# Cross-attention and ternary feed-forward on eight cores: front by projection chunk, value projections behind the first maxima, later slots for the second matrix's sums

**Profile.** How to read it: one execution, slowest core, us unless ns; L and a number is a source line. 1 busy time by engine, 2 the same in 40 slices (tenths; PEclk the granted TensorE clock), 3 DMA queues, 4 the chain that set the end, 5 groups by cost and what they waited for, 6 DMA issues and landing times.

```text
span 138.7 us, 2092 instructions; the slowest of 8 cores (134.1 to 138.7 us)
## 1 busy us (share of the span) xinstructions
PE 117.6 (85%) x707; PEld 57.3 (41%) x707; DVE 105.3 (76%) x211; ACT 92.5 (67%) x132; POOL 68.9 (50%) x78
## 2 busy tenths in 40 slices
PE   6982799999958799997299999997998697989990
PEld 2432557666724224342034343443543243335440
DVE  3518759798897998777434989799999886999902
ACT  3771311283599999992867999876879806877340
POOL 4006600367727440079999352079999441139800
PEclk9999559999999999999856999999999779999999
DMA  3999889469997999609992428421200000000011
GB/s 41 269 297 317 301 110 185 102 162 299 270 246 285 257 281 276 164 7 333 250 358 81 120 77 270 156 75 47 76 0 5 0 0 2 0 0 2 0 76 76
DMA packets 11995, 20.36 MB, mean 147 GB/s; under 512 B 1432, under 2 KB 9240, under 8 KB 10960
## 3 DMA queue, kind: packets, MB, share of 16 engines
q1 hardware_dynamic: 11984, 20.23, 53.0%
HBM read 13.90 MB, written 1.31 MB: 110 GB/s over the span
## 4 chain that ended last, share of the span: by engine, by line
DVE 29%; PE 27%; SPq 19%; DMA 13%; issue 5%; ACT 3%; POOL 2%; POOLq 0%
SPq L264 9%; SPq L271 8%; DMA x_in<-in_x 6%; DMA w_raw<-in_w 5%; PE ps_o L490 4%; PE ps_b L474 4%; DVE sums_t L959 4%; DVE neg_max L917 4%; PE ps_a L436 4%; DVE tern L950 3%; DMA q_t<-w_raw 3%; PE ps_b L390 3%; PE ps_a L577 2%; PE ps_a L527 2%; SPq L293 2%
## 5 line engine op out<-in xcount | busy, mean ns | idle before, releaser
L917 DVE TENSOR_REDUCE neg_max<-ps_a 128x1 f32<-128x512 f32 x64 | 41.0, 685 | 12.0 <-PE ps_a L436 11.8
L747 ACT ACTIVATE weights<-ps_b 128x1024 f32<-128x1024 f32 x32 | 32.1, 1022 | 2.3 <-PE ps_b L474 1.8
L1134 POOL TENSOR_SCALAR w_raw<-w_raw,w_scale 128x1024 f32<-128x1024 f32 x16 | 19.2, 1198 | 14.7 <-DVE w_scale L943 14.7
L490 PE MATMUL ps_o<-weights,v 128*32 128x256 f32 x256 | 21.0, 405 | 3.8 <-ACT weights L747 3.6
L436 PE MATMUL ps_a<-k_t,q_t 96*128 96x512 bf16 x64 | 22.0, 400 | 1.6 <-DVE neg_max L917 0.5
L474 PE MATMUL ps_b<-q_t,k_t 104*128 104x256 bf16 x128 | 20.5, 287 | 2.0 <-ACT q_t L729 1.9
L1144 POOL TENSOR_SCALAR tern<-w_raw 128x1024 bf16<-128x1024 f32 x16 | 16.9, 1055 | 1.8 <-POOL w_raw L1134 0.7
L474 PEld LDWEIGHTS ps_b<-q_t,k_t 104*128 104x128 bf16 x128 | 11.5, 101 | 12.8 <-issue 8.3
L436 PEld LDWEIGHTS ps_a<-k_t,q_t 96*128 96x128 bf16 x64 | 6.0, 100 | 12.9 <-DVE neg_max L917 9.7
L390 PE MATMUL ps_b<-tern 128*128 128x256 f32 x32 | 9.9, 447 | 0.8 <-ACT tern L703 0.8
L1119 POOL TENSOR_TENSOR w_raw<-w_raw 128x768 f32<-128x768 f32 x3 | 5.4, 1808 | 10.1 <-DVE w_raw L888 10.1
(11 more groups left out here) (142 smaller groups left out, 184.2 us busy)
## 6 DMA issues: line engine op xcount, KB each, us to landing
w_raw<-in_w SPq DMA_DIRECT2D x7, 1024.0 KB, 8.7
k_t<-w_raw SPq DMA_DIRECT2D x24, 128.0 KB, 4.8
q_t<-w_raw SPq DMA_DIRECT2D x24, 64.0 KB, 4.3
tern<-in_wq SPq DMA_DIRECT2D x1, 1024.0 KB, 10.5
w_raw<-in_w SPq DMA_DIRECT2D x2, 512.0 KB, 5.9
out_dram<-o_sb SPq DMA_DIRECT2D x6, 128.0 KB, 3.1
wout<-in_wout SPq DMA_DIRECT2D x1, 768.0 KB, 4.7
tern<-in_wk SPq DMA_DIRECT2D x1, 512.0 KB, 5.0
```

Source lines behind the costliest of these rows:

```text
L490: mm = pe.matmul(ps_o[bass.ts(h, 32), 0:QUERIES], columns[:, at:at + 2 * HD], weights[:, kt, bass.ts(h, QUERIES)], start=(kt == 0), stop=( ...
L747: act.activation(weights[:, kt, :], ps_b[kt % 2][:, :], ACT.Exp, scale=SCALE).then_inc(exp_done, 1)
L917: dve.tensor_reduce(neg_max[:, g, n:n + 1], ps_a[k % 2][:, :], AX.X, ALU.max, negate=True).then_inc(a_taken, 1)
L1134: pool.tensor_scalar(piece, piece, w_scale[:, m:m + 1], ROUND, ALU.mult, ALU.add).then_inc(w_rounded, 1)
```

**Timings so far.**

| | before |
|---|---|
| time, median of 2 runs | 141.19 us (141.04 to 141.34) |
| profiled execution, its own time | 140.69 us |
| its span on the slowest core (core 5) | 138.7 us |
| spans of the 8 cores | 134.1 to 138.7 us |
| PE busy | 117.6 us (85%) |
| DVE busy | 105.3 us (76%) |
| ACT busy | 92.5 us (67%) |
| POOL busy | 68.9 us (50%) |
| DMA moved | 20.36 MB, 147 GB/s mean |
| chain that ended last, by engine | DVE 29%, PE 27%, SyncE's queue 19%, DMA 13% |

**Reference program.**

```python
def layer(x, ctx, pos):                              # x (4, 512, 512), ctx (4, 512, 256), pos (4, 512, 2)
    h = layernorm(x)
    q = rope((h @ Wq).heads(32, 16), pos)            # 32 heads of 16
    k, v = split(ctx @ Wkv)
    k = rope(k.heads(32, 16), pos)
    w = softmax(q @ k.T / sqrt(16))                  # per head, 512 keys
    x = x + (w @ v) @ Wout + bout
    h = rms_norm(layernorm(x), gamma)
    h = gelu(bit_linear(h, w1))                      # 512 -> 2048
    return x + bit_linear(h, w2)                     # 2048 -> 512

def bit_linear(x, w):
    # activations rounded to 8-bit integers by each row's largest magnitude,
    # weights to -1, 0, 1 by the mean of |w| over the whole matrix
    return round_rows(x) @ round_ternary(w).T
```

**Modification.**

- Loads: x comes right after the positions, as one transfer; the weights of K and Q come by chunk (chunks 0 and 1 one at a time, then V's weights, then chunks 2 and 3); the first matrix comes in eight pieces of 1024 columns instead of five; the copy of the selector rows to the other groups is cut in two and issued later.
- TensorE: the value projections leave the front; tile 0 is made just ahead of group 0's maxima, tile 1 behind them, tiles 2 and 3 between the first `logits_b` tiles. The maxima of group 1 are spread among these.
- VectorE: the rotation of K's chunk 3 goes behind group 0's maxima; the lower parts of chunk 0's queries are made by GpSimd (`first_queries`).
- ScalarE: three pieces of the first matrix are summed ahead of the first exponential and five in slots 0 to 4 (before: five ahead, three in slots 1 to 3); the second matrix's eight pieces are summed in slots 9 to 11, 13 to 15, 17 and 18 (before: 5, 6, 9, 10, 13, 14, 17, 18). The first selector row block is written as pairs of bf16 in one float32.
- The total of the first sums is taken two maxima later in group 1.

`load_w(1, 1)` and later loads of the second matrix wait for the same chunks as before.

```diff
-W_LOADS = (0, 2048, 4096, 5120, 6144, 8192), (0, 2048, 4096, 6144, 8192)
+W_LOADS = tuple(range(0, 8193, 1024)), (0, 2048, 4096, 6144, 8192)
...
-SUM1_SLOTS, SUM2_SLOTS = (1, 2, 3), (5, 6, 9, 10, 13, 14, 17, 18)
+SUM1_SLOTS, SUM2_SLOTS = (0, 1, 2, 3, 4), (9, 10, 11, 13, 14, 15, 17, 18)
...
+        wq = early.take(CH, CH, P)
+        wk = early.take(CH, CCH, P)
...
+        table_room.at = KT * GH * QUERIES - 2 * SPAN
+        trig_t = table_room.take(2, SPAN)
...
+                def load_projections(first, end):
+                    for to, name, landed in ((wk, "wk", wk_landed), (wq, "wq", wq_landed)):
+                        sp.dma_start(to[:, first:end, :, :], A[name][first:end].rearrange("c p i m -> p c i m")).then_inc(landed[first], 16)
+
+                def copy_selectors(half):
+
+                    first, end = ((1, GROUPS // 2), (GROUPS // 2, GROUPS))[half]
+                    sp.wait_ge(first_selector, 1)
+                    sp.dma_start(k_t[ROWS:ROWS + MROWS, first:end, :, :].rearrange("p s h k -> p s (h k)"),
+                                 k_t[ROWS:ROWS + MROWS, 0, :, :].rearrange("p h k -> p (h k)").unsqueeze(1).broadcast_to([MROWS, end - first, GH * KEYS])
+                                 ).then_inc(selectors[half], 16)
...
                 sp.dma_start(pos, A["pos"]).then_inc(pos_landed, 16)
-                sp.dma_start(wk, A["wk"]).then_inc(wk_landed, 16)
+                sp.dma_start(x_in[:, :, :], A["x"]).then_inc(x_landed, 16)
                 sp.dma_start(ctx_t, A["ctx_t"]).then_inc(ctx_landed, 16)
-                for n in range(QT):
-                    sp.dma_start(x_in[:, n, :], A["x"][n]).then_inc(x_landed[n], 16)
-                sp.dma_start(wq, A["wq"]).then_inc(wq_landed, 16)
+                for c in range(2):
+                    load_projections(c, c + 1)
                 sp.dma_start(wv, A["wv"]).then_inc(wv_landed, 16)
-                load_w(0, 0)
-
-                sp.wait_ge(first_selector, 1)
-                sp.dma_start(k_t[ROWS:ROWS + MROWS, 1:SLOTS, :, :].rearrange("p s h k -> p s (h k)"),
-                             k_t[ROWS:ROWS + MROWS, 0, :, :].rearrange("p h k -> p (h k)").unsqueeze(1).broadcast_to([MROWS, SLOTS - 1, GH * KEYS])
-                             ).then_inc(selectors, 16)
-
+                load_projections(2, CH)
+                for piece in range(2):
+                    load_w(0, piece)
                 for k in range(2):
                     for part in range(PARTS):
                         move_first(k, part)
-                load_w(0, 1)
+                for piece in (2, 3):
+                    load_w(0, piece)
                 move_part(1, 0)
-                load_w(0, 2)
+                load_w(0, 4)
                 move_part(1, 1)
-                load_w(0, 3)
+                load_w(0, 5)
                 move_part(1, 2)
-                load_w(0, 4)
+                copy_selectors(0)
+                load_w(0, 6)
                 move_part(2, 0)
+                load_w(0, 7)
                 move_part(2, 1)
                 load_w(1, 0)
                 move_part(2, 2)
+                copy_selectors(1)
                 for part in range(PARTS):
                     move_part(3, part)
                 for c in (2, 3):
...
-                    if kt >= 2:
-                        pe.wait_ge(v_copied, kt - 1)
+                    if kt >= 2 and halves[0] == 0:
+                        pe.wait_ge(v_copied, kt)
...
-                        pe.wait_ge(v_copied, KT - 1)
+                        pe.wait_ge(v_copied, 1)
...
-                project_v(0)
                 project_k(2)
                 project_q(2)
                 project_k(3)
-                project_v(1)
-                project_v(2, (0,))
-
+                project_v(0)
                 logits_a(0, 0)
                 logits_a(0, 1)
                 for n in range(2, A_TILES):
                     if n < 6:
                         project_q(3, (n - 2,))
-                    if n == 6:
-                        project_v(2, (1,))
                     logits_a(0, n)
+                project_v(1)
+                turn_max(0)
+                logits_a(1, 0)
+                logits_a(1, 1)
+                logits_b(0, 0)
+                project_v(2)
+                logits_a(1, 2)
+                logits_a(1, 3)
+                logits_b(0, 1)
                 project_v(3)
-                turn_max(0)
-                for n in range(A_TILES):
-                    logits_a(1, n)
-                    if n in (1, 3, 5):
-                        logits_b(0, n // 2)
+                logits_a(1, 4)
+                logits_a(1, 5)
+                logits_b(0, 2)
+                logits_a(1, 6)
+                logits_a(1, 7)
                 for g in range(GROUPS):
...
-                    if g == 0 and kt == 0:
+                    if g == 0 and kt == 2:
...
-                act.activation(k_t[ROWS:P, 0, :, :], selector[ROWS:P, :].unsqueeze(2).broadcast_to([P - ROWS, GH, KEYS]), ACT.Copy).then_inc(first_selector, 1)
+                pairs = k_t[ROWS:P, 0, :, :].rearrange("p h t -> p (h t)").bitcast(F32).rearrange("p (h t) -> p h t", h=GH)
+                act.activation(pairs, selector[ROWS:P, :].unsqueeze(2).broadcast_to([P - ROWS, GH, KEYS // 2]), ACT.Copy, scale=TWO_ONES).then_inc(first_selector, 1)
...
-                copy_v(0)
-                high(1)
                 sum_piece(0)
                 sum_piece(1)
+                high(1)
+                copy_v(0)
                 middle(1)
+                high(2)
+                sum_piece(2)
+                copy_max(0)
+                middle(2)
                 copy_v(1)
-                high(2)
-                copy_v(2)
-                sum_piece(2)
-                sum_piece(3)
-                middle(2)
-                copy_max(0)
-                sum_piece(4)
                 for slot in range(KT * GROUPS):
                     g, kt = slot // KT, slot % KT
                     exponent(g, kt)
                     if slot == 0:
+                        copy_v(2)
+                    if slot == 1:
                         copy_v(3)
                         high(3)
...
                 rotate_k(0)
                 first_sum(0, keys)
-                first_remainder(0, keys)
+                first_remainder()
                 rotate_q(0)
-                first_lowest(0, keys)
                 first_sum(1, queries)
+                first_lowest()
                 rotate_k(1)
-                first_remainder(1, queries)
-                first_lowest(1, queries)
                 rotate_q(1)
                 rotate_k(2)
                 rotate_q(2)
-                rotate_k(3)
                 for n in range(A_TILES):
                     take_max(0, n)
                 split_high(0)
                 split_low(0)
+                rotate_k(3)
                 rotate_q(3)
                 for n in range(A_TILES):
                     take_max(1, n)
                 split_high(1)
                 split_low(1)
                 for g in range(GROUPS):
-                    if g == TOTAL_GROUPS[0]:
-                        add_sums(0)
                     for n in range(A_TILES):
                         if g + 2 < GROUPS:
                             take_max(g + 2, n)
                         if g + 2 < GROUPS:
                             cut_pieces(g, n)
-                        if n == 0 and g == TOTAL_GROUPS[1]:
-                            add_sums(1)
+                        if (n, g) in ((2, TOTAL_GROUPS[0]), (0, TOTAL_GROUPS[1])):
+                            add_sums(TOTAL_GROUPS.index(g))
                         if n == (7 if g == TOTAL_GROUPS[0] else 4) and g in TOTAL_GROUPS:
                             scale_weights(TOTAL_GROUPS.index(g))
...
+                def first_queries():
+
+                    cols = slice(KEYS, SPAN)
+                    pool.wait_ge(first_high[1], 1)
+                    pool.tensor_tensor(rot[:, 0, cols], rot[:, 0, cols], parts[:, 0, 0, cols], ALU.subtract).then_inc(first_rest[1], 1)
+                    pool.wait_ge(first_mid[1], 1)
+                    pool.tensor_tensor(parts[:, 0, 2, cols], rot[:, 0, cols], parts[:, 0, 1, cols], ALU.subtract).then_inc(first_low[1], 1)
...
+                pool.wait_ge(xn_done, QT)
...
+                first_queries()
                 for c in range(1, CH):
                     add(c)
...
+    chunks = lambda w, c: np.ascontiguousarray(w.reshape(c, P, CH, P).transpose(2, 1, 0, 3))
...
-        "wq": rows(np.asarray(L0_xattn_Wq)[:, order], CH),
-        "wk": rows(wkv[:, :DIM][:, order], CCH),
+        "wq": chunks(np.asarray(L0_xattn_Wq)[:, order], CH),
+        "wk": chunks(wkv[:, :DIM][:, order], CCH),
...
-        arrays["x"] = np.ascontiguousarray(x[b, own].reshape(QT, P, DIM))
+        arrays["x"] = rows(x[b, own], QT)
```

More of the change, by code:

```diff
@@ L46 @@
 MROWS = 2 * GH
+TWO_ONES = float(np.array([0x3F803F80], np.uint32).view(np.float32)[0])
 A_TILES = GH * QT
@@ L147, in build @@
```

(60 more changed lines are left out.)

**Forecast.** The prediction took the end as set by nearly gapless work after the first exponential (ScalarE, then TensorE). Front 4 us net plus stall 2 us made 6 us, giving 135.2 us, range 132 to 139.

**After the run.** Run time went up by 0.91%.

| | before | after |
|---|---|---|
| time, median (34 and 35 runs) | 141.05 us | 141.53 us |
| ratio after to before, 95% interval | | 1.0091 (1.0053 to 1.0130) |
| profiled execution, its own time | 140.69 us | 143.05 us |
| its span, slowest core | 138.7 us (core 5) | 141.3 us (core 1) |
| PE / DVE / ACT / POOL busy | 117.6 / 105.3 / 92.5 / 68.9 us | 118.3 / 105.4 / 92.2 / 69.9 us |

The change makes the kernel slower by 0.9%. Some executions of any kernel here are some per cent longer than its others: ratios with an interval leave these out, medians in us hold all runs.

A forecast was written before the change was run, and what follows sets the result against it.

The forecast's parts named there:

- x earlier, maxima near 26 us, first exponential near 35.5, 7 us ahead: Front: x about 3 us earlier, group 0's maxima from 33.04 to near 26 us, first exponential from 42.82 to near 35.5.
- ScalarE gives back 3 us behind the first exponential, so 4 us net: After the first exponential: two sums and a value copy moved there cost full ScalarE about 3 us, leaving 4 us net.
- 2 us from the removed stall: Second matrix's third sum: later slots remove its 3.03 us load wait and TensorE's 3.37 us stand; counted as 2 us.
- The way to the other side, 142.5 us: Strongest counter-case: DMA engines deliver no earlier, ScalarE waits in slots 3, 4 and 11 with more sums left; 142.5 us.

**Why the prediction was wrong.**

It forecast 135.2 us (132 to 139) and faster; measured were 141.53 us and a ratio of 1.0091.

The main cause of the outcome: an earlier first exponential does not move the end. The lead, 6.1 us at the first exponential, was spent by the sixth, because TensorE, which got two of the four value projections in this stretch, is busy 18.4 of its 20.2 us there (before: 14.0 of 14.6). Further on both kernels run into a wait for one small store, which takes in much of what is gained ahead of it. With 4 us of ScalarE's work taken out of the first stretch the kernel took 142.5 us, with 140.3 before on the same chip; with the store moved out of the way as well it took 138.1 us, a ratio of 0.9849 (0.976 to 0.9938). The new front alone, without the new slots for the second matrix's sums, gave a ratio of 1.0034 (0.9978 to 1.009): nothing measurable.

- **x earlier, maxima near 26 us, first exponential near 35.5, 7 us ahead.** Right at the ends: x was used at 7.1 instead of 9.9 us (it had stood behind three transfers, one more than the prediction read), the maxima began at 24.7 to 27.7 us on the eight cores, the first exponential at 34.9 instead of 41.0 (medians), 6.1 us ahead. The step between missed on the slowest core: the query projection did not start earlier, because K's projection waited 2.40 us for its weights and took 3.45 us instead of 1.96 at a lower clock.
- **ScalarE gives back 3 us behind the first exponential, so 4 us net.** This is the step that failed. The 3.1 us of moved work was counted, but only along ScalarE's list. From the first to the sixth exponential the slowest core took 19.9 us against 12.4 in the kernel before, 7.5 us more: 3.1 of work (two sums of 1.25, a copy of 0.6) and 4.2 of waits (2.86 for a value projection that took 3.68 us at a lower clock instead of 1.89, and 0.40 and 0.93 further on). By the medians of the eight cores it is 20.2 against 14.6 us, 5.5 more, which leaves nothing of the lead that can be told from scatter. Two of the four value projections left the front and landed here, on TensorE, whose list was not added up. With ScalarE's sums cut by 4 us the sixth exponential came at 53.4 us, against 52.5 to 55.2 with whole sums: no gain that shows, for TensorE was still busy 17.7 of the 19.0 us.
- **The prediction took the earlier start as real work saved.** More than half was borrowed: with the selector copies and the first matrix's last piece put back in SyncE's list, the first exponential fell back by 3.4 us, and the second matrix's loads were issued at 56.8 us, where the five kernels with the full new front have 57.8 to 60.3. The DMA engines, at a share of 1.01 before and 1.06 after in 40 to 50 us, carry the same 20.36 MB either way.
- **2 us from the removed stall.** It gave nothing. The wait of 3.03 us for the load did go (0.57 us left on the slowest core, at most 1.29 on any), and the new slots alone, put into the kernel before, took it away on every core, for a ratio of 1.0024 (0.9962 to 1.0085). Right behind it stood a second wait, 2.11 us before and 4.33 us after, for the store of group 0's output. It is issued behind three loads of 1 MB and takes 11.5 us to land on the slowest core (12.3 on two others), where the median of such stores is 2.5. With it issued ahead of the loads the ratio came down from 1.0091 (1.0053 to 1.0130) to 0.9965 (0.989 to 1.004): its wait cost the changed kernel about 1.8 us. The sums that used to run in the shadow of the waits now follow them: three instead of two between the fourteenth and the seventeenth exponential, which take 5.9 us instead of 4.8. The Trainium skill, *DMA: Bandwidth & Descriptors*, section on queues, rings and completion order, says that each DMA engine consumes descriptors in ring order. The store's wait, gone when it was issued ahead of the loads, agrees.
- **The way to the other side, 142.5 us.** The right direction and nearly the right time: it said that the DMA engines deliver no earlier. The loads were in fact issued later (60.3 against 58.6 us, medians of one execution each), but the wait showed chiefly at the store, ahead of the fourteenth exponential. Of the waits for pieces that it named, those of the first matrix in slots 3 and 4 did not come, and the one for the second matrix's load in slot 11 was at most 1.29 us.
- **Slower rather than equal.** The third sum behind the wait is worth about 1 us in the slots, and on the new front the two slot orders differ by 0.6% of the 0.9% in all. That is the best reading, but it is not shown: the halves alone gave 1.0034 (0.9978 to 1.009) for the front and 1.0024 (0.9962 to 1.0085) for the slots, and both intervals hold 1. Whether the later issue of the loads has a part stays open as well: with the copies put back and the loads early the kernel took 141.8 us with 140.9 before, in runs that scatter by several microseconds.
- **What moving the store did not bring.** In the changed kernel the stretch with the wait became 4.3 us shorter, and between the seventeenth and the twenty-first exponential 2.6 us were lost again. In the kernel before, the same edit gained 1.5 us and lost 2.6, and that kernel became slower, 1.0141 (1.0032 to 1.0251). So, as one execution of each shows it, the wait hid work that takes longer once it starts earlier; one sign of why stands in the last section.

**What to carry to other kernels.**

A lead at the front is worth what is left of it at the next point where another chain joins; follow it there slot by slot before adding it to a sum, and add up the list of every engine in between, not of the busiest alone. When a wait is to be removed, read the wait that stands right behind it. A small transfer that somebody waits for is a candidate to go ahead of megabytes that nobody needs yet; but this gave 1.25% in the changed kernel and cost 1.4% in the kernel before, so it is to be measured.

**What the runs showed that was not expected.**

VectorE's small instructions stretch beside GpSimd. With the store moved in the kernel before, a cast of 128x8 took 0.92 us and a subtraction of 128x8 took 1.20 us, against 0.19 and 0.20 us when GpSimd was idle, and TensorE waited 1.80 us for them. It is so in all ten traces, on all cores: of these casts and subtractions, the 582 that ran while GpSimd was idle took 0.20 us at most, and of the 698 that ran beside GpSimd 398 took over 0.3 us, up to 1.68. No run takes GpSimd's work away, so the cause is read from the timelines and not isolated. The Trainium skill, *SBUF — State Buffer*, section on who interferes with whom, says that a VectorE instruction with two SBUF inputs contends with a GpSimd instruction that reads SBUF, that a cast in a two-port mode contends with GpSimd too, and that the one that comes second is blocked fully. These rows agree with it. Taking a stall out ahead of GpSimd's rounding can therefore pull more of VectorE's work beside it, which would fit the 2.6 us lost in both kernels; how much of them it makes was not measured.
